# Feed-forward inside attention: the x chain one step later, its scales behind the output sum, and gate and up weights rounded while x arrives

## The chip, the cores and the metric

The kernel is one program on one core of a Trainium2 chip. The metric is the device time of one execution in microseconds (us); less is better. TensorE (PE), VectorE (DVE), ScalarE (ACT), GpSimd (POOL) and the DMA queue issued by SyncE (SP) each run their own instructions in their written order and meet at semaphores.

## What is computed

A pre-norm network of two layers. The change touches the first layer only, which adds causal attention with 16 heads and a feed-forward layer whose operands are rounded block by block to FP4:

```
x  = inputs                                  # 4 x 1024 tokens x 128
xn = layernorm(x)
x  = x + attention(xn) + ffn(xn)

attention: QKV = xn @ Wqkv.T + b; S = exp(QK^T/8 - max) / (sum + ghost), causal; (S @ V) @ Wo.T + bo
ffn:       gate = q(x) @ q(w_gate).T; y = q(x) @ q(w_up).T
           h = silu(gate) * y;  out = q(h) @ q(w_down).T
q(v):      per block of 16: scale = max(max|v|/6, 1e-12); round v/scale to {0,.5,1,1.5,2,3,4,6}; times scale
```

The second layer (eight layers of linear attention and a mixture of experts) follows and stays as it is.

## The kernel before, in words

**First block** (`first_norm`, lines 154 to 306). The four batches of x arrive by DMA into `resid`, with the feed-forward weights (`w_rows`, `wd_rows`) and later the attention weights (`w_raw`) on the same queue. Per batch DVE takes the statistics (L275, L278), POOL inverts the root (L200 to L203), ACT normalises chunks of 512 tokens (L245), PE transposes them into one of four PSUM banks (L227), ACT keeps the high half of the split (L251) and DVE the low half (L288). A bank is reused once its low half is out, so chunk c waits for the low half of chunk c-4. DVE's written order is: statistics of the four batches, with the low halves of the batch before between them; then the FP4 rounding of gate and up weights (ten linked instructions on 768 columns, L101 to L113); the last two low halves; the rounding of the down weights (352 columns); at last the low half of the attention weights (L306), which needs ACT's `w_hi` (L260). Attention begins when all engines have left this block (L532 is its first matmul).

**Attention** (`attention`). A turn t is one batch and one pair of heads; there are 32. In a turn PE works on two of them at once: scores, exponentials and values of turn t, and projection, row maxima and V of turn n = t + 1. A turn is cut into steps; step s holds score units 2s and 2s+1 of t (`scores`, L569 to L575), two rows of Q K^T of n for the maxima (`rows`, L546 to L555), and values of t (`values`, L587). V is projected for two head pairs at once, so only in turns whose n is even (steps 3 and 4); 15 turns with scores have it, called turns with V here.

PE writes rows, projections, denominators (`denominators`, L595), turned maxima (`turn_neg`, L602), V, output and all feed-forward results into two slots of `work`, which `fills` hands out in turn, one after the other, in the order of the program:

```
        for t in range(-1, TURNS + 1):
            for fill in fills(t):
                self.place[fill] = turn % 2, self.filled[turn % 2]
```

Each fill therefore waits until the reader of the fill two before it has released the slot. Row maxima are released by DVE (`maxes`, L821), V by `keep_v` (L859, DVE), output by `add_out` (L876, DVE), denominators by ACT's logarithm (L739).

One token tile of the feed-forward layer rides along in each turn, a chain over four engines: ACT normalises the tile (L748); DVE makes its block scales (`ffn_scale_x`, L879 to L883, four linked instructions); POOL divides (`ffn_divide_x`, L1003); DVE masks the exponent (`ffn_binades_x`, L886, L887); POOL rounds and scales back (`ffn_round_x`, L1008 to L1012); PE transposes (`ffn_turn_x`, L631); ACT keeps it (`ffn_keep_x`, L754); PE multiplies by gate and up (`ffn_up`, L637); ACT copies (`ffn_keep_up`, L759); DVE clamps the gate (`ffn_clamp`, L902); ACT makes the sigmoid; POOL multiplies (`ffn_gate`, `ffn_h`); then the same rounding for h (`ffn_scale_h`, `ffn_divide_h`, `ffn_binades_h`, `ffn_round_h` L918/L919, `ffn_scale_back_h` L1032), `ffn_turn_h` (L645) and `ffn_down` (L653) on PE, and `ffn_add` (L925).

POOL's own work is the sum of the exponentials (`total`, L983 to L998), unit by unit; the feed-forward pieces are put behind numbered units.

## Time and profile before

| | us |
|---|---|
| median of 3 runs (lowest to highest) | 2441.18 (2436.02 to 2444.81) |
| the profiled execution | 2442.11 |
| its span, first to last instruction | 2440.3 |
| first block, to attention's first matmul | 61.1 |
| attention, to about | 1370 |

Over the span PE is busy 2195.6 us (90%), DVE 1753.7 (72%), POOL 1592.5 (65%), ACT 1499.9 (61%); the mean granted TensorE clock is 0.968 of full speed. The page's slices show PE at nine tenths or more from the second slice to the end of attention. Matmul ends are modelled and overlap, so PE's idle time is read from its waits.

### The profile page before, as it was taken

Reading aid. Unit: us, or ns where it says so; the run is one execution under the profiler, and the core shown is the slowest. Engines: PE = TensorE matmul, PEld = TensorE weight load, DVE = VectorE, ACT = ScalarE, POOL = GpSimd, SP = SyncE. Lnnn points to the kernel's source line nnn. Section 1 sums busy time; section 2 is a strip of 40 time slices with the busy share of each in tenths; the row PEclk is TensorE's granted clock in tenths of the full one; section 3 lists DMA queues with packets and bytes.
Section 4 is the critical chain, followed back from the end, with each engine's and each line's share of the span. In section 5 each row is a group of like instructions: output and inputs, shape, how many; then the busy total and the mean of one; then the engine's idle time right before and its main releaser. Section 6 shows DMA issues by size and latency. Waiting matters only on the chain. (4 is left out here: it accounts for less than half of the span.)

```text
span 2440.3 us, 42533 instructions
## 1 busy us (share of the span) xinstructions
PE 2195.6 (90%) x13914; PEld 1446.7 (59%) x13914; DVE 1753.7 (72%) x4355; ACT 1499.9 (61%) x2635; POOL 1592.5 (65%) x1756
## 2 busy tenths in 40 slices
PE   1999999999999999999999847999999999996994
PEld 1666666666666656665666525666666666664773
DVE  5666666666666666666666456888888888884995
ACT  3444544544454445444544456888888888896883
POOL 4457665665656566656565635888788788884564
PEclk9999999999999999999999978999999999998997
DMA  2200000000000000000000010000000000000554
GB/s 88 109 3 2 3 3 3 3 3 2 2 3 2 3 2 4 2 3 2 3 1 1 1 53 6 15 15 16 14 15 17 11 18 16 7 7 19 159 161 142
DMA packets 59061, 57.51 MB, mean 24 GB/s; under 512 B 9953, under 2 KB 44193, under 8 KB 58721
## 3 DMA queue, kind: packets, MB, share of 16 engines
q1 hardware_dynamic: 52800, 42.54, 5.9%
q0 software_dynamic: 4992, 10.30, 1.3%
q10 hardware_dynamic: 1056, 2.10, 0.3%
q8 instruction: 102, 1.67, 0.3%
q14 instruction: 111, 0.90, 0.1%
HBM read 36.31 MB, written 18.60 MB: 23 GB/s over the span
## 5 line engine op out<-in xcount | busy, mean ns | idle before, releaser
L725 ACT ACTIVATE probT<-score_t 128x512 f32<-128x512 f32 (+3 forms) x768 | 335.1, 488 | 609.1 <-PE score_t L575 604.9
L991 POOL TENSOR_TENSOR prob_sum<-prob_sum,probT 128x1024 f32<-128x1024 f32 (+3 forms) x256 | 421.1, 1645 | 73.0 <-ACT probT L725 56.8
L587 PE MATMUL av<-probT,v_sb 128*64 128x512 f32 (+3 forms) x1536 | 302.0, 516 | 0.0
L821 DVE TENSOR_REDUCE neg_part<-work 128x2 f32<-128x1024 f32 (+3 forms) x256 | 250.0, 1018 | 59.7 <-PE work L555 57.5
L998 POOL TENSOR_TENSOR prob_sum<-probT 128x768 f32<-128x768 f32 x64 | 134.9, 2108 | 158.1 <-ACT probT L725 158.1
L1615 PE MATMUL l_bank<-l_h,l_w 128*128 128x512 f32 x512 | 230.4, 593 | 1.0 <-ACT l_x L1719 1.0
L1747 DVE TENSOR_SCALAR l_xhat<-l_bank,l_mv,l_rstd 128x128 f32<-128x128 f32 x512 | 173.2, 401 | 47.1 <-POOL l_rstd L1507 42.9
L1664 ACT ACTIVATE l_h<-l_bank,l_col 128x512 f32<-128x512 f32 x256 | 175.3, 686 | 23.6 <-PE l_bank L1582 22.6
L587 PEld LDWEIGHTS av<-probT,v_sb 128*64 128x64 f32 x1536 | 98.9, 140 | 149.0 <-issue 105.4
L821 DVE TENSOR_REDUCE neg_max<-work 128x2 f32<-128x256 f32 (+3 forms) x128 | 103.3, 826 | 106.6 <-PE work L555 106.6
L1579 PE MATMUL l_bank<-l_x_hi,l_w_hi 128*128 128x512 f32 x256 | 156.4, 611 | 1.2 <-ACT l_h L1664 0.7
L569 PE MATMUL score_t<-q_high,k_high 64*128 64x512 f32 (+3 forms) x768 | 153.7, 393 | 3.4 <-ACT probT L725 3.4
L983 POOL TENSOR_SCALAR_AFFINE_SELECT probT<-probT 128x256 f32<-128x256 f32 x256 | 104.8, 410 | 76.4 <-ACT probT L725 76.3
L1507 POOL TENSOR_TENSOR l_rstd<-l_var,l_power 128x4 f32<-128x4 f32 x128 | 146.6, 1145 | 10.7 <-POOL l_var L1503 0.2
L555 PE MATMUL work<-k_high,q_low 64*128 64x512 f32 (+3 forms) x768 | 153.2, 389 | 0.0
L1982 POOL DMA_INDIRECT parts<-e_y_rows,e_to_row x92 | 100.8, 1096 | 74.0 <-ACT e_y_rows L2062 52.3
L1615 PEld LDWEIGHTS l_bank<-l_h,l_w 128*128 128x128 f32 x512 | 92.5, 190 | 93.1 <-issue 91.7
L546 PE MATMUL work<-k_high,q_high 64*128 64x512 f32 (+3 forms) x768 | 136.1, 345 | 2.1 <-DVE k_low L850 1.0
L548 PE MATMUL work<-k_low,q_high 64*128 64x512 f32 (+3 forms) x768 | 135.8, 344 | 0.0
L571 PE MATMUL score_t<-q_high,k_low 64*128 64x512 f32 (+3 forms) x768 | 134.7, 343 | 0.0
L575 PE MATMUL score_t<-neg_row,ones_r 64*128 64x512 f32 (+3 forms) x768 | 134.2, 342 | 0.0
L573 PE MATMUL score_t<-q_low,k_high 64*128 64x512 f32 (+3 forms) x768 | 133.8, 341 | 0.0
(301 smaller groups left out, 6092.6 us busy)
## 6 DMA issues: line engine op xcount, KB each, us to landing
e_w_raw<-in_e_w SPq DMA_DIRECT2D x46, 256.0 KB
sorted_rows<-sink SPq DMA_DIRECT2D x1, 6072.0 KB, 19.1
e_rows<-sorted_rows SPq DMA_DIRECT2D x23, 264.0 KB, 3.4
l_w<-in_l_w SPq DMA_DIRECT2D x16, 256.0 KB, 2.9
resid<-in_x SPq DMA_DIRECT2D x4, 512.0 KB, 7.4
ffn_x_raw<-in_x SPq DMA_DIRECT2D x32, 64.0 KB, 1.8
out<-resid SPq DMA_DIRECT2D x8, 256.0 KB, 2.3
w_raw<-in_wqkv SPq DMA_DIRECT2D x1, 1536.0 KB, 8.2
```

Of the source, the lines that this page charges most:

```text
L546: pe.matmul(to[h], q_hi[half(h), par, q], k_hi[half(h), par, key], start=True, stop=False)
L555: ins = pe.matmul(to[h], q_lo[half(h), par, q], k_hi[half(h), par, key], start=False, stop=True)
L569: pe.matmul(to[h], k_hi[half(h), par, key], q_hi[half(h), par, q], start=True, stop=False)
L587: ins = pe.matmul(av[half(h), c0:CH], v_sb[:, t // 2 % 2, j, t % 2 * P + h * DH:t % 2 * P + h * DH + DH], probT[:, n % RING, h, c0:CH], st ...
L725: act.activation(probT[:, n % RING, h, c0:CH], st[:, (2 * n + h) % 3, c0:CH], ACT.Exp, scale=SCALE)\
L821: slots.release(dve.tensor_reduce(to.rearrange("p h a -> p (h a)"), work[:, slots.at("rows", n, r), :, 0:width], AX.X, ALU.max, negate=Tru ...
L991: pool.tensor_tensor(to, to, slot, ALU.add).then_inc(summed.sem, 1)
L1507: pool.tensor_tensor(rstd[s][:, r, :], var[s][:, r, :], power[:], ALU.pow).then_inc(rs[s].sem, 1)
L1579: pe.matmul(to[:], w1_hi[u][:, w], x1_hi[:, r, :], start=True, stop=False)
L1615: ins = pe.matmul(bank[SHORT][:], w2_sb[u_(m)][:, f, :], h[:, f, :], start=(f == 0), stop=(f == FC - 1))
L1664: act.activation(h[:, f, :], bank[F1 + f % 2][:], ACT.Gelu_apprx_tanh, bias=one(m, BF + f))\
L1747: ins = dve.tensor_scalar(xhat[s][:, r, at], b_[:, at], mv[s][:, r, t, 0:1], rstd[s][:, r, t:t + 1], ALU.subtract, ALU.mult)
```

## The change

Two parts, in instructions that all exist already; none is added or dropped.

In the first block DVE rounds the gate and up weights right after the statistics of the first batch, then takes the statistics of the other three, then two low halves, the rounding of the down weights and the other six low halves. PE turns the gate and up weights ahead of chunk 2.

In attention, DVE's `ffn_scale_x` goes from step 4 to the end of step 5, behind `add_out`; `ffn_binades_x` from the end of step 5 to behind the maxima of rows 0 and 1 of the next turn; `ffn_clamp` from step 3 to step 4. PE's `ffn_turn_x` and `ffn_up` and ACT's copies of them go one step later (1 to 2, 2 to 3), with the table of fills; ACT's sigmoid from step 4 to 5. POOL's pieces go to other units: `ffn_round_x` from 11 to 1 of the next turn, `ffn_divide_x` from 10 to 11, `ffn_h` from 9 to 0 of the next turn, `ffn_gate` from 7 to 9, `ffn_divide_h` from 3 to 4, `ffn_scale_back_h` from 6 to 7.

```diff
--- before.py
+++ after.py
@@ -219,17 +219,21 @@
 
         @block.tensor
         def _(pe):
+            def turn_weights():
+                pe.wait_ge(wlinks.sem, FP4_LINKS + 2)
+                for j in range(6):
+                    pe.transpose(bank[GATE + j // 3][:, j % 3 * P:(j % 3 + 1) * P], wq_rows[:, j, :], k.ident[:])\
+                      .then_inc(wturned.sem, 1)
+
             pe.wait_ge(k.made.sem, CONSTANTS)
             for c in range(CHUNKS):
+                if c == 2:
+                    turn_weights()
                 pe.wait_ge(normed.sem, c + 1)
                 hold(pe, lo_kept, c - 3)
                 for t in range(TC):
                     ins = pe.transpose(bank[c % 4][:, t * P:(t + 1) * P], xn[:, c % 4, t, :], k.ident[:])
                 ins.then_inc(turned.sem, 1)
-            pe.wait_ge(wlinks.sem, FP4_LINKS + 2)
-            for j in range(6):
-                pe.transpose(bank[GATE + j // 3][:, j % 3 * P:(j % 3 + 1) * P], wq_rows[:, j, :], k.ident[:])\
-                  .then_inc(wturned.sem, 1)
             pe.wait_ge(wlinks.sem, 2 * FP4_LINKS + 2)
             for j, (at, w) in enumerate(IC):
                 pe.transpose(bank[DOWN][0:w, j * P:(j + 1) * P], wdq_rows[:, at:at + w], k.ident[:])\
@@ -291,17 +295,17 @@
             wchain = Chain(dve, wlinks)
             wchain.link(dve.memset(w_rows[96:P, 2, :], 0.0))
             wchain.link(dve.memset(w_rows[96:P, 5, :], 0.0))
-            for b in range(BATCH):
-                statistics(b)
-                if b:
-                    low_half(2 * b - 2)
-                    low_half(2 * b - 1)
+            statistics(0)
             dve.wait_ge(raw.loaded, 96)
             quantize_weights(w_rows[:].rearrange("p t d -> p (t d)"), wq_rows[:].rearrange("p t d -> p (t d)"),
                              6 * D // QB)
-            low_half(CHUNKS - 2)
-            low_half(CHUNKS - 1)
+            for b in range(1, BATCH):
+                statistics(b)
+            low_half(0)
+            low_half(1)
             quantize_weights(wd_rows[:], wdq_rows[:], INNER // QB)
+            for c in range(2, CHUNKS):
+                low_half(c)
             dve.wait_ge(w_split.sem, 1)
             dve.tensor_tensor(raw.w_lo[:], w_raw[:], raw.w_hi[:].bitcast(F32), ALU.subtract)
 
@@ -392,12 +396,11 @@
     steps = [
         [("rows", t, 10)] * lives(t) + [("rows", t, 11)] * lives(t)
         + [("qk", n, 0), ("qk", n, 1)] * lives(n),
-        [("rows", n, 0), ("rows", n, 1)] * lives(n) + [("neg", t, 1)] * lives(t) + [("den", t - 1, 1)] * lives(t - 1)
-        + [("ffn_x", n)] * lives(n),
-        [("rows", n, 2), ("rows", n, 3)] * lives(n) + [("ffn_up", n)] * lives(n)
+        [("rows", n, 0), ("rows", n, 1)] * lives(n) + [("neg", t, 1)] * lives(t) + [("den", t - 1, 1)] * lives(t - 1),
+        [("rows", n, 2), ("rows", n, 3)] * lives(n) + [("ffn_x", n)] * lives(n)
         + [("out", t - 1, 1)] * second(t - 1),
         [("rows", n, 4), ("rows", n, 5)] * lives(n) + [("den", t, 0)] * lives(t)
-        + [("v", n, 0)] * (lives(n) and n % 2 == 0),
+        + [("ffn_up", n)] * lives(n) + [("v", n, 0)] * (lives(n) and n % 2 == 0),
         [("rows", n, 6), ("rows", n, 7)] * lives(n) + [("neg", n, 0)] * lives(n)
         + [("ffn_h", t)] * lives(t) + [("v", n, 1)] * (lives(n) and n % 2 == 0),
         [("rows", n, 8), ("rows", n, 9)] * lives(n) + [("ffn_down", t)] * lives(t) + [("out", t, 0)] * second(t),
@@ -685,9 +688,9 @@
                         denominators(t, 0)
                     if step == 4 and then:
                         turn_neg(n, 0)
-                    if step == 1 and then:
+                    if step == 2 and then:
                         ffn_turn_x(n)
-                    if step == 2 and then:
+                    if step == 3 and then:
                         ffn_up(n)
                     if step == 4 and now:
                         ffn_turn_h(t)
@@ -792,8 +795,6 @@
                     exps(t, 3)
                 if lives(t - 1):
                     invert(t - 1, 1)
-                if then:
-                    ffn_keep_x(n)
                 if lives(t + 2):
                     ffn_normalise(t + 2)
                 for step in range(2, 6):
@@ -801,14 +802,16 @@
                         exps(t, 2 * step)
                         exps(t, 2 * step + 1)
                     if step == 2 and then:
-                        ffn_keep_up(n)
+                        ffn_keep_x(n)
                     if step == 2 and now:
                         copy_av(t, 0)
                     if step == 3 and now:
                         invert(t, 0)
+                    if step == 3 and then:
+                        ffn_keep_up(n)
                     if step == 4 and now:
                         ffn_keep_h(t)
-                    if step == 4 and then:
+                    if step == 5 and then:
                         ffn_sigmoid(n)
 
         @block.vector
@@ -926,7 +929,6 @@
                                                 work[:, slots.at("ffn_down", m), 0, 0:P], ALU.add), "ffn_down", m)
 
             ffn_scale_x(0)
-            ffn_binades_x(0)
             for t in range(-1, TURNS + 1):
                 n, now, then = t + 1, lives(t), lives(t + 1)
                 if now:
@@ -938,6 +940,8 @@
                     keep_low(n, 1)
                     maxes(n, 0)
                     maxes(n, 1)
+                if then:
+                    ffn_binades_x(n)
                 if now:
                     spread_neg(t, 1)
                     ffn_scale_h(t)
@@ -965,12 +969,10 @@
                         ffn_binades_h(t)
                     if step == 3 and now:
                         ffn_round_h(t)
-                    if step == 3 and then:
+                    if step == 4 and then:
                         ffn_clamp(n)
-                    if step == 4 and lives(t + 2):
+                    if step == 5 and lives(t + 2):
                         ffn_scale_x(t + 2)
-                    if step == 5 and lives(t + 2):
-                        ffn_binades_x(t + 2)
 
         @block.gpsimd
         def _(pool):
@@ -1033,23 +1035,22 @@
                     .then_inc(hq_done.sem, 1)
 
             ffn_divide_x(0)
-            ffn_round_x(0)
             for t in range(-1, TURNS):
                 for u in range(UNITS):
                     if lives(t):
                         total(t, u)
-                    if u == 3 and lives(t):
+                    if u == 0 and lives(t):
+                        ffn_h(t)
+                    if u == 1 and lives(t + 1):
+                        ffn_round_x(t + 1)
+                    if u == 4 and lives(t):
                         ffn_divide_h(t)
-                    if u == 6 and lives(t):
+                    if u == 7 and lives(t):
                         ffn_scale_back_h(t)
-                    if u == 7 and lives(t + 1):
+                    if u == 9 and lives(t + 1):
                         ffn_gate(t + 1)
-                    if u == 9 and lives(t + 1):
-                        ffn_h(t + 1)
-                    if u == 10 and lives(t + 2):
+                    if u == 11 and lives(t + 2):
                         ffn_divide_x(t + 2)
-                    if u == 11 and lives(t + 2):
-                        ffn_round_x(t + 2)
 
 
 def second_norm_and_routing(nc, k, router_w, router_b, prefetch):
```

In the changed kernel line numbers are four higher in most of the first block (the transposes of x, L227, become L235), three higher in `attention`, and two higher in POOL's part.

DVE late in a turn with V, before (L859 keep_v, L879 to L883 x scales, L821 maxima, L925 and L876 the two sums into `resid`, L886/L887 x binades):

```order
L859 TENSOR_TENSOR v_sb<-work,bv_b 128x1024
L879 TENSOR_REDUCE ffn_x_max<-ffn_x 128x8
L881 TENSOR_SCALAR ffn_x_scale<-ffn_x_max 128x8
L882 RECIPROCAL ffn_x_inverse<-ffn_x_scale 128x8
L883 TENSOR_SCALAR ffn_x_inverse<-ffn_x_inverse 128x8
L821 TENSOR_REDUCE neg_part<-work 128x2 x2
L925 TENSOR_TENSOR resid<-resid,work 128x128
L876 TENSOR_TENSOR resid<-resid,work 128x512
L886 TENSOR_SCALAR ffn_x_tmp<-ffn_x_tmp 128x128
L887 TENSOR_SCALAR ffn_x_tmp<-ffn_x_tmp 128x128
L821 TENSOR_REDUCE neg_part<-work 128x2 x2
L833 TENSOR_TENSOR neg_max<-neg_part 128x8
```

And now:

```order
L862 TENSOR_TENSOR v_sb<-work,bv_b 128x1024
L905 TENSOR_SCALAR ffn_sigmoid<-ffn_gate_up 128x352
L824 TENSOR_REDUCE neg_part<-work 128x2 x2
L928 TENSOR_TENSOR resid<-resid,work 128x128
L879 TENSOR_TENSOR resid<-resid,work 128x512
L882 TENSOR_REDUCE ffn_x_max<-ffn_x 128x8
L884 TENSOR_SCALAR ffn_x_scale<-ffn_x_max 128x8
L885 RECIPROCAL ffn_x_inverse<-ffn_x_scale 128x8
L886 TENSOR_SCALAR ffn_x_inverse<-ffn_x_inverse 128x8
L824 TENSOR_REDUCE neg_part<-work 128x2 x2
L836 TENSOR_TENSOR neg_max<-neg_part 128x8
L837 CAST neg_cols<-neg_max 128x2x4
```

The scales no longer stand between V and the maxima of rows 8 and 9; one clamp does, and the scales stand behind the output sum, where the binades were.

PE in the middle of the same turn, before (L595 the denominators, L587 values; `work_free0` and `work_free1` are the two slots):

```order
L569 MATMUL score_t<-q_high,k_high 128x512 [waits exped]
L569 MATMUL score_t<-q_high,k_high 128x512
L571 MATMUL score_t<-q_high,k_low 128x512 x2
L573 MATMUL score_t<-q_low,k_high 128x512 x2
L575 MATMUL score_t<-neg_row,ones_r 128x512 x2
L595 MATMUL work<-prob_sum,ones 64x512 [waits probs_summed,work_free0]
L595 MATMUL work<-prob_sum,ones 64x512
L587 MATMUL av<-probT,v_sb 64x512 [waits av_out,exped]
L587 MATMUL av<-probT,v_sb 64x512
```

And now:

```order
L572 MATMUL score_t<-q_high,k_high 128x512 [waits exped]
L572 MATMUL score_t<-q_high,k_high 128x512
L574 MATMUL score_t<-q_high,k_low 128x512 x2
L576 MATMUL score_t<-q_low,k_high 128x512 x2
L578 MATMUL score_t<-neg_row,ones_r 128x512 x2
L598 MATMUL work<-prob_sum,ones 64x512 [waits probs_summed,work_free1]
L598 MATMUL work<-prob_sum,ones 64x512
L640 MATMUL work<-wguT,ffn_x_turned 128x352 [waits work_free0]
L640 MATMUL work<-wguT,ffn_x_turned 128x352
L590 MATMUL av<-probT,v_sb 64x512 [waits av_out,exped]
```

The gate and up matmul (L640) stands behind the denominators instead of ahead of this stretch, and waits for the other slot.

POOL over the end of a turn and the start of the next, before (L1003 x divide, L1008 to L1012 x rounding, L1022 h, L983 to L998 the sums):

```order
L1022 TENSOR_TENSOR ffn_gate_up<-ffn_gate_up,ffn_sigmoid 128x352
L983 AFFINE_SELECT probT<-probT 128x2x128
L991 TENSOR_TENSOR prob_sum<-prob_sum,probT 128x2x256
L1003 TENSOR_TENSOR ffn_x_tmp<-ffn_x,ffn_x_inverse 128x128
L983 AFFINE_SELECT probT<-probT 128x2x128
L991 TENSOR_TENSOR prob_sum<-prob_sum,probT 128x2x128
L1008 TENSOR_TENSOR ffn_x_tmp<-ffn_x_tmp 128x128
L1010 TENSOR_TENSOR ffn_x_tmp<-ffn_x_tmp 128x128
L1012 TENSOR_TENSOR ffn_x_tmp<-ffn_x_tmp,ffn_x_scale 128x128
L983 AFFINE_SELECT probT<-probT 128x2x128 x2
L997 COPY prob_sum<-probT 128x2x128
L998 TENSOR_TENSOR prob_sum<-probT 128x2x384
```

And now:

```order
L985 AFFINE_SELECT probT<-probT 128x2x128
L993 TENSOR_TENSOR prob_sum<-prob_sum,probT 128x2x128
L1005 TENSOR_TENSOR ffn_x_tmp<-ffn_x,ffn_x_inverse 128x128
L985 AFFINE_SELECT probT<-probT 128x2x128
L1024 TENSOR_TENSOR ffn_gate_up<-ffn_gate_up,ffn_sigmoid 128x352
L985 AFFINE_SELECT probT<-probT 128x2x128
L999 COPY prob_sum<-probT 128x2x128
L1000 TENSOR_TENSOR prob_sum<-probT 128x2x384
L1010 TENSOR_TENSOR ffn_x_tmp<-ffn_x_tmp 128x128
L1012 TENSOR_TENSOR ffn_x_tmp<-ffn_x_tmp 128x128
L1014 TENSOR_TENSOR ffn_x_tmp<-ffn_x_tmp,ffn_x_scale 128x128
L985 AFFINE_SELECT probT<-probT 128x2x128
```

The x rounding left its place ahead of the turn's first mask for one behind unit 1, and h came to the turn's first unit.

## Rows read from the trace of the kernel before

**Rows 1.** Windows by stage: length, PE, PEld, DVE, ACT, POOL busy, PEclk, DMA, GB/s.

```profile
100.00:1370.00 1270.00, 1210.77 (x9556) 783.77 (x9554) 839.58 (x1310) 619.17 (x1287) 797.36 (x825) 0.98 0.01 3
```

**Rows 2.** Who PE waited for, 100 to 1370 us: total, times, longest.

```profile
PE work L653 <- DVE neg_part L821: 35.6, 31, 2.2
PE work L602 <- DVE neg_part L821: 9.7, 15, 0.7
```

**Rows 3.** Timeline of PE, line 653 in seven turns; start, length, idle before.

```profile
117.67 0.93 PE L653 MATMUL work<-wdT,ffn_h_turned 128*128 128x128 f32 x6 [0.22 <-DVE neg_part L821]
...
282.24 0.94 PE L653 MATMUL work<-wdT,ffn_h_turned 128*128 128x128 f32 x6 [0.22 <-DVE neg_part L821]
...
323.94 0.93 PE L653 MATMUL work<-wdT,ffn_h_turned 128*128 128x128 f32 x6 [2.14 <-DVE neg_part L821]
...
363.74 0.94 PE L653 MATMUL work<-wdT,ffn_h_turned 128*128 128x128 f32 x6 [0.22 <-DVE neg_part L821]
...
405.45 1.65 PE L653 MATMUL work<-wdT,ffn_h_turned 128*128 128x128 f32 x6 [2.15 <-DVE neg_part L821]
...
448.27 0.93 PE L653 MATMUL work<-wdT,ffn_h_turned 128*128 128x128 f32 x6 [0.22 <-DVE neg_part L821]
...
1363.05 0.93 PE L653 MATMUL work<-wdT,ffn_h_turned 128*128 128x128 f32 x6 [0.22 <-DVE neg_part L821]
```

**Rows 4.** Busy time by stretch around the third of these waits.

```profile
405.40:408.00 2.60, 2.55 (x10) 1.71 (x12) 1.15 (x2) 0.00 (x0) 2.43 (x5) 0.50 0.00 0
```

**Rows 5.** Timeline of DVE late in a turn with V.

```profile
736.93 0.28 DVE L879 TENSOR_REDUCE ffn_x_max<-ffn_x 128x8 f32<-128x128 f32 x1
...
737.78 1.63 DVE L883 TENSOR_SCALAR ffn_x_inverse<-ffn_x_inverse 128x8 f32<-128x8 f32 x1
...
739.32 2.08 DVE L821 TENSOR_REDUCE neg_part<-work 128x2 f32<-128x1024 f32 x2
```

**Rows 6.** Timeline of PE, DVE and POOL in the middle of that turn.

```profile
717.66 1.45 PE L637 MATMUL work<-wguT,ffn_x_turned 128*128 128x352 f32 x4
...
719.06 2.40 POOL L998 TENSOR_TENSOR prob_sum<-probT 128x1024 f32<-128x1024 f32 x1 [5.07 <-ACT probT L725]
...
719.25 2.41 DVE L887 TENSOR_SCALAR ffn_h_tmp<-ffn_h_tmp 128x352 f32<-128x352 f32 x1
...
721.80 1.56 DVE L821 TENSOR_REDUCE neg_part<-work 128x2 f32<-128x1024 f32 x2
...
723.09 1.08 PE L595 MATMUL work<-prob_sum,ones 128*64 128x512 f32 x4
...
729.63 0.34 DVE L902 TENSOR_SCALAR ffn_sigmoid<-ffn_gate_up 128x352 f32<-128x352 f32 x1
```

**Rows 7.** Timeline of the first block, and one row of its DMA issues.

```profile
3.87 0.43 SPq L2264 DMA_DIRECT2D bias_b<-in_wo_bias  x1
...
21.05 1.65 ACT L245 ACTIVATE n_x<-resid,n_shift,rstd 128x128 f32<-128x128 f32 x4 [7.15 <-POOL n_shift L203]
...
28.85 1.65 ACT L245 ACTIVATE n_x<-resid,n_shift,rstd 128x128 f32<-128x128 f32 x4 [3.65 <-POOL n_shift L203]
...
39.42 0.94 DVE L101 TENSOR_REDUCE w_block_max<-w_rows 128x48 f32<-128x768 f32 x1
...
42.02 2.76 ACT L260 ACTIVATE w_hi<-w_raw 128x3072 fp32r<-128x3072 f32 x1
...
48.03 1.90 DVE L110 TENSOR_TENSOR w_fp_tmp<-w_fp_tmp 128x768 f32<-128x768 f32 x1
...
49.96 0.96 DVE L111 TENSOR_TENSOR w_fp_tmp<-w_fp_tmp 128x768 f32<-128x768 f32 x1
...
57.45 3.36 DVE L306 TENSOR_TENSOR w_lo<-w_raw,w_hi 128x3072 fp32r<-128x3072 f32 x1
...
61.11 0.77 PE L532 MATMUL work<-x_hi,w_hi 128*128 128x512 f32 x1 [2.75 <-PEq L151]
...
bias_b<-in_wo_bias SPq DMA_DIRECT2D x1, 64.0 KB, 5.3
```

## The prediction

> **What bounds the kernel now.** I read the busy time by stage first. In attention PE is busy 1210.8 of 1270 us, DVE 840 and POOL 797 [rows 1]: PE sets the pace there, and time can come only from what PE waits for or from its clock. So the waits of PE come next: the longest are 35.6 us before the down matmul of line 653, in 31 turns, and 9.7 us before the turned maxima of line 602, in 15 [rows 2]. The timeline of line 653 splits the first: 0.22 us in a turn without V, 2.14 or 2.15 in one with V [rows 3]; 15 x 2.14 + 16 x 0.22 = 35.6, so it is the same in every turn. The matmul waits for its slot, and the slot for DVE's maxima of row 8. They began at 739.32, because DVE was at the x scales from 736.93 on; one link of these, over 8 columns, lasted 1.63 us, where the reduction over 128 columns took 0.28 [rows 5].
>
> The same rows show the clock. From 282.24 to 363.74, two turns, is 81.50 us; from 363.74 to 448.27 it is 84.53 [rows 3], with the same wait in both. After the first wait the down matmuls took 0.93 us, after the second 1.65 [rows 3], and PE got 0.50, the lower level of 1.2 GHz, though it had work [rows 4]. Between the first and the last of the 31 lie 1245.38 us, or 15 pairs of turns. At 81.50 each they would take 1222.5: the lower clock costs 22.9 us.
>
> In the first block PE matters little. Its end is DVE's: the rounding of gate and up weights from 39.42, the rest, and the low half of the attention weights from 57.45, after which attention begins at 61.11 [rows 7].
>
> **First block.** The ten links of the rounding took 12.5 us: 39.42 to 51.9, the ninth starting at 49.96 [rows 7]. They now start when the last small load has landed, 3.87 + 5.3 = 9.2. Five of the ten are as wide as the ninth, 0.96 us when nothing disturbs, so 7 us is the least; 12.5 is the most I have a row for. I take 10, since POOL still runs beside it, in shorter pieces than its adds of 512 columns. So it ends at 19.2, and the second batch's statistics wait behind it. I allow 5.3 us from there to ACT's chunk 2 (an estimate: the 7.8 us from one batch to the next, 21.05 to 28.85, hold statistics, root and the wait for low halves), so ACT starts it at 24.5 in place of 21.05. From then on the statistics no longer wait for low halves. Of the 7.8 us a batch, ACT idled 3.65; it needs 4.15. Before, ACT came to the attention weights at 42.02, that is 21.05 + 2 x 7.8 + 5.4; now at 24.5 + 2 x 4.15 + 5.4 = 38.2. Then 2.76 for the high half, 3.36 for the low half and 0.3 to leave the block: 44.6, a gain of 16.5 us. If the x chain gets no faster, 42.02 + 6.4 = 48.4, a gain of 12.7; with the rounding at 7 us, 19.5. The rounding of the down weights lies beside ACT's normalising; if POOL doubles it, the transposes of chunk 6 come some 2 us late, which the bounds hold.
>
> A row bears on this: the link of 768 columns at 48.03 took 1.90 beside POOL's adds, the one at 49.96, with them gone, 0.96 [rows 7]; that DVE is held up by POOL is shown, the reverse is not. The Trainium skill (SBUF — State Buffer, "Who interferes with whom") says that a VectorE instruction with two SBUF inputs and a GpSimd instruction that reads SBUF share a port pair as an exclusive lock, and that the one that issues first blocks the other. By that the rounding, now beside POOL's constants, would hold these up too, with the second batch's root queued behind them, and the gain would be nearer 12.7 than 16.5.
>
> **The scales out of step 4.** After V, DVE now does one clamp, 0.34 us [rows 6], and goes to the maxima of row 8: from some 737.25 in place of 739.32. Two maxima take 2.08 together [rows 5], the wider one, which releases the slot, some 1.1: 738.4. PE would have been ready at 740.59 - 2.16 = 738.4 by the wait. So about 0.1 is left: 15 x (2.14 - 0.1) = 30.6 us gained. The 0.22 of the other turns stays: there PE's own row 8 comes last. The clamp also leaves the place ahead of row 6, which shortens the 0.65 before line 602 by some 0.25: 15 x 0.25 = 3.8 gained.
>
> **Gate and up behind the denominators.** This one costs. In turns with V the second link of the h binades took 2.41 us, since POOL's add had begun 0.2 earlier; the maxima of row 4 began only at 721.80 and released their slot near 722.9; PE's denominators followed at 723.09 without a wait [rows 6]. The gate and up matmul at 717.66 (1.4 us) used to stand ahead; now it stands behind, so PE is ready at 721.7. DVE and POOL hang on the scores ahead of it and gain only the 0.3 us of the transpose that also moved. So PE waits until some 722.8: 1.1 us, 15 x 1.1 = 16.5 lost. From below: nothing, if the link isn't caught; from above the whole 1.4 and a little, 21. I take 1.1, as link and add stand to one another as before. In turns without V the output sum comes ahead of the binades and POOL's add is over by then: no cost.
>
> **Clock.** With the 2.14 us gone the largest wait of PE is that 1.1, and nothing in the rows shows a fall after a shorter one: 22.9 gained, at worst nothing.
>
> **At no cost.** POOL's x rounding behind unit 1 pushes units 2 and 3 back by about 1.5 us; POOL idles 5.07 ahead of unit 5's add [rows 6], which covers it. The x binades now stand ahead of the turned maxima on DVE, some 0.5 us; PE's scores of unit 4 need these, and values of two units on PE cover them. Without that cover it is 31 x 0.5 = 15.5. The x scales behind the output sum, about 1 us, have PE's first scores and row 10 as cover; where that fails is the last rival. ACT's copies move with PE's matmuls; its normalising, and so SP's loads, stay.
>
> **Sum.** -16.5 - 30.6 - 3.8 + 16.5 - 22.9 = -57.3 us, from 2442.1 of the profiled execution: **2385**. That execution is 0.9 above the median, which I neglect.
>
> **Rivals.**
> *The clock keeps falling.* The two waits left in a turn with V (1.1 and 0.4) come to 1.5 where they were 2.8. For it: of two equal waits one was followed by the lower clock, one not [rows 3, 4], so length alone doesn't decide. Against: turns without V, with their short waits, show none. Then 2385 + 22.9 = 2408. The Trainium skill (TensorE: Matmul & The Clock Gate, "A second HAM failure mode: psum-queue depth-cycling") tells of a kernel whose clock kept oscillating on short, frequent idle times between groups of matmuls; it is this rival's rule, and the turns without V speak against it. Chance 0.17.
> *No wait at the denominators*, the link not being caught: 2385 - 16.5 = 2369. Chance 0.12.
> *The clamp is caught instead.* It reads and writes SBUF beside POOL's adds, as the link of 1.63 us did [rows 5]. Then line 653 waits as before, the clock falls as before, and only the first block and line 602 gain against the denominators: 2442.1 - 16.5 - 3.8 + 16.5 = 2438, no change. Against: by then POOL will mostly be waiting for this clamp itself. Chance 0.07.
> *Slower: the scales at the turn's end.* If POOL's sums catch two of the four links, each 1.4 us over, the chain ends late and holds the maxima of row 10, for whose slot PE's projection waits. From some 0.6 us behind row 10 (an estimate) it costs; at 2 us in 31 turns, 62, and waits so long keep the clock falling: 2385 + 62 + 23 = 2470. Against: after the output sum POOL has little left but the divide that waits for these scales. Chance 0.06.
>
> **How the numbers follow.** The forecast keeps 0.58. Its own range, first block 12.7 to 19.5 and the denominators 0.6 to 1.6 us, is 2374 to 2396. With the first two rivals, their bounds and the 0.5 us waits that I put at nothing, 2364 to 2418; outside lie the last two, 0.13, and tails. A measurement tells from no change about 0.3%, 7.3 us. Faster by more: 0.58 + 0.17 + 0.12 = 0.87; the same 0.07; slower 0.06.
>
> **What would show it.** First matmul of attention near 44.6; the wait before the down matmul 0.3 us or less in turns with V; a new wait of some 16 us in all before the denominators, in 15 turns; pairs of turns of 80.3 us, all alike; clock 1.00 throughout attention. A down matmul that still waits 2 us, a projection that waits at the start of each turn, or pairs that differ by 3 us would make the prediction wrong.

## The result

| us | before | after |
|---|---|---|
| median (lowest to highest) | 2438.6 (2433.05 to 2444.81) | 2377.69 (2375.18 to 2380.06) |
| runs | 4 | 4 |
| profiled execution, span | 2440.3 | 2374.3 |
| first matmul of attention | 61.11 | 44.15 |
| first to last down product, 15 pairs of turns | 1245.38 | 1200.17 |
| mean granted clock | 0.968 | 0.978 |

The ratio is 0.9749, with a 95% interval of 0.9721 to 0.9778: faster by 2.5%. Run again later (e10), the changed kernel took 2379.36 us against 2439.05 (0.9755, 0.9742 to 0.9768). By the medians the change gains 60.9 us, by the spans of the two profiled executions 66.0: the one of before lies 3.5 us above its median, the one of after 1.6 below. The terms below are read from these two executions.

### The profile page after: what moved, and what is told of

The parts are those of the page before. It is cut to its first block and busy times, and to the rows that moved or that the text cites. A ratio compares the mean times of both kernels' runs of the same rounds, so it can differ in the third digit from the quotient of the medians.

```text
span 2374.3 us, 42501 instructions
## 1 busy us (share of the span) xinstructions
PE 2169.1 (91%) x13914; PEld 1433.7 (60%) x13914; DVE 1745.6 (74%) x4355; ACT 1495.1 (63%) x2635; POOL 1594.5 (67%) x1756
## 5 line engine op out<-in xcount | busy, mean ns | idle before, releaser
L993 POOL TENSOR_TENSOR prob_sum<-prob_sum,probT 128x1024 f32<-128x1024 f32 (+3 forms) x256 | 415.9, 1624 | 51.3 <-ACT probT L728 28.0
L590 PE MATMUL av<-probT,v_sb 128*64 128x512 f32 (+3 forms) x1536 | 288.4, 496 | 0.0
L985 POOL TENSOR_SCALAR_AFFINE_SELECT probT<-probT 128x256 f32<-128x256 f32 x256 | 120.0, 469 | 71.9 <-ACT probT L728 71.9
L1983 POOL DMA_INDIRECT parts<-e_y_rows,e_to_row x92 | 94.4, 1026 | 77.6 <-ACT e_y_rows L2063 56.0
```

The lines of the kernel that those rows point to most:

```text
L590: ins = pe.matmul(av[half(h), c0:CH], v_sb[:, t // 2 % 2, j, t % 2 * P + h * DH:t % 2 * P + h * DH + DH], probT[:, n % RING, h, c0:CH], st ...
L993: pool.tensor_tensor(to, to, slot, ALU.add).then_inc(summed.sem, 1)
L1983: pool.indirect_dma_start(k.parts[:, :], bass.IndirectOffsetOnAxis(ap=to_row[:, u, t:t + 1], axis=0), ys[:, u % 2, t, :], None).then_inc(l ...
```

## The profile after

First attention by stage, the row that answers to [rows 1] (length, PE, PEld, DVE, ACT, POOL busy, PEclk, DMA share, GB/s):

```profile
100.00:1310.00 1210.00, 1173.41 (x9436) 760.80 (x9436) 823.37 (x1301) 609.10 (x1272) 792.72 (x820) 1.00 0.01 3
```

The clock is 1.00 throughout (PEclk is the third figure from the end, here and in the stretches below). Whom PE waited for in attention (60 to 1320 us; total us, times, longest), answering to [rows 2]:

```profile
PE work L598 <- DVE neg_part L824: 12.6, 15, 0.8
PE work L648 <- DVE neg_part L824: 8.3, 31, 0.3
PE work L605 <- DVE neg_part L824: 6.2, 16, 0.4
PE work L656 <- DVE neg_part L824: 3.6, 16, 0.2
```

Line 656 is the down matmul, 653 before. Its 35.6 us are 3.6 now, and its waits have become 16: the turns with V have none. The turned maxima (602, now 605) went from 9.7 us in 15 waits to 6.2 in 16, that is from 0.65 to 0.39 each. The denominators (598) are new, 12.6 us or 0.84 in each turn with V. The row of line 648 is no part of the change: the kernel before has the same wait at its line 645, 8.3 us. Down matmuls on PE's timeline (start, length, idle before), answering to [rows 3]:

```profile
99.36 0.94 PE L656 MATMUL work<-wdT,ffn_h_turned 128*128 128x128 f32 x6 [0.23 <-DVE neg_part L824]
...
139.59 0.94 PE L656 MATMUL work<-wdT,ffn_h_turned 128*128 128x128 f32 x6
...
179.40 0.94 PE L656 MATMUL work<-wdT,ffn_h_turned 128*128 128x128 f32 x6 [0.23 <-DVE neg_part L824]
...
259.36 0.93 PE L656 MATMUL work<-wdT,ffn_h_turned 128*128 128x128 f32 x6 [0.23 <-DVE neg_part L824]
...
339.38 0.94 PE L656 MATMUL work<-wdT,ffn_h_turned 128*128 128x128 f32 x6 [0.22 <-DVE neg_part L824]
...
419.40 0.93 PE L656 MATMUL work<-wdT,ffn_h_turned 128*128 128x128 f32 x6 [0.23 <-DVE neg_part L824]
...
1299.53 0.93 PE L656 MATMUL work<-wdT,ffn_h_turned 128*128 128x128 f32 x6 [0.23 <-DVE neg_part L824]
```

The pairs are 80.04, 79.96, 80.02 and 80.02, and (1299.53 - 99.36) / 15 = 80.01. Before, some were 81.50 and others 84.53. The new wait comes about as the prediction had it; in the middle of a turn with V, DVE, POOL and PE show:

```profile
199.10 2.46 POOL L1000 TENSOR_TENSOR prob_sum<-probT 128x1024 f32<-128x1024 f32 x1 [1.73 <-ACT probT L728]
...
199.34 2.42 DVE L890 TENSOR_SCALAR ffn_h_tmp<-ffn_h_tmp 128x352 f32<-128x352 f32 x1
...
201.67 1.54 DVE L824 TENSOR_REDUCE neg_part<-work 128x2 f32<-128x1024 f32 x2
...
202.94 1.08 PE L598 MATMUL work<-prob_sum,ones 128*64 128x512 f32 x4 [0.84 <-DVE neg_part L824]
```

The link is caught by POOL's add (it takes 2.42 us in place of 0.34 while the add runs), the maxima start behind it, and the denominators stand until their slot is free.

The first block on DVE, POOL, ACT and PE, answering to [rows 7]:

```profile
9.30 0.95 DVE L101 TENSOR_REDUCE w_block_max<-w_rows 128x48 f32<-128x768 f32 x1 [1.88 <-DMA bias_b<-in_wo_bias]
...
16.95 0.96 DVE L113 TENSOR_TENSOR wq_rows<-w_fp_tmp,w_scale 128x768 f32<-128x768 f32 x1
...
19.62 0.64 DVE L282 BATCH_NORM_AGGREGATE mean_var<-n_stats 128x2 f32<-128x6 f32 x8
...
39.88 3.97 DVE L310 TENSOR_TENSOR w_lo<-w_raw,w_hi 128x3072 fp32r<-128x3072 f32 x1 [1.96 <-ACT w_hi L264]
```

```profile
11.90 4.20 POOL L333 TENSOR_SCALAR_AFFINE_SELECT tile_mask<-tile_mask 128x512 f32<-128x512 f32 x4
...
20.98 0.25 POOL L200 TENSOR_SCALAR n_var<-mean_var 128x8 f32<-128x8 f32 x1
...
30.76 9.86 POOL L217 TENSOR_TENSOR resid<-resid,bias_b 128x512 f32<-128x512 f32 x8
```

```profile
23.65 1.65 ACT L249 ACTIVATE n_x<-resid,n_shift,rstd 128x128 f32<-128x128 f32 x4 [9.72 <-POOL n_shift L203]
...
37.09 2.75 ACT L264 ACTIVATE w_hi<-w_raw 128x3072 fp32r<-128x3072 f32 x1
...
44.15 0.77 PE L535 MATMUL work<-x_hi,w_hi 128*128 128x512 f32 x1 [6.96 <-PEq L151]
```

The rounding runs from 9.30 to 17.91, ACT comes to the attention weights at 37.09 in place of 42.02, and attention begins 16.96 us earlier. The fourfold selection of `tile_mask` on POOL took 4.20 us beside the rounding (3.75 to 4.21 in the experiments with this first block); in the kernel before, with DVE at other work, this:

```profile
11.80 2.97 POOL L329 TENSOR_SCALAR_AFFINE_SELECT tile_mask<-tile_mask 128x512 f32<-128x512 f32 x4
```

**Where the time went**, by span: up to the first matmul -16.96; from there to the first down product -1.35; 15 pairs -45.2; behind them -2.5. Together -66.0.

## The experiments

**The first block alone, and the attention alone.** e1 is the kernel before with the first block's part of the diff, e2 the changed kernel with that part taken back.

> The first block of the change with attention as it was before. My theory (first block 17 us, PE's waits 22 us, clock 23 us): about 2422 us, first matmul of attention at 44 us, the wait of 2.14 us before the down matmul in all 15 turns with V, and pairs of turns of 81.5 to 84.5 us with the clock falling in most of them. Rival, the clock depends on when attention starts and not on the wait: all pairs near 81.5 us and about 2399 us.

> The new order in attention with the first block as it was. My theory: about 2394 us, first matmul at 61 us, pairs of turns of 80.0 us, clock 1.00 throughout attention, 0.84 us before the denominators. Rival, the clock depends on when attention starts: it falls in some turns here, and the time is 2400 to 2417 us.

e1: 2418.08 us, ratio 0.9933 (0.9908 to 0.9958). e2: 2396.88, 0.9848 (0.9816 to 0.9881). In e1 the first matmul stands at 44.06, the waits are those of before, and the pairs of unlike length are there again; its down matmuls in three turns with V:

```profile
142.70 0.94 PE L657 MATMUL work<-wdT,ffn_h_turned 128*128 128x128 f32 x6 [2.15 <-DVE neg_part L825]
...
224.18 1.65 PE L657 MATMUL work<-wdT,ffn_h_turned 128*128 128x128 f32 x6 [2.15 <-DVE neg_part L825]
...
308.54 1.41 PE L657 MATMUL work<-wdT,ffn_h_turned 128*128 128x128 f32 x6 [2.15 <-DVE neg_part L825]
```

81.48 and 84.36 us lie between them; the 15 pairs take 1245.6, where 15 x 81.48 = 1222.2: the lower clock costs 23.4 us, as before. In e2 attention begins at 61.13, the pairs are 80.0 and the clock is 1.00. The clock's share thus belongs to the attention part and not to the time at which attention starts. The two parts add up within the intervals: 0.9933 x 0.9848 = 0.978, against 0.975; in the spans of the profiled executions they gain 19.2 and 45.9 us, together 65.1 of 66.0. Which of the reorderings in the first block gives what was not tried.

The falls of the clock are not scattered: in e1 the pairs come in the order 81.5, 84.5 and 83.1 us five times over. A pair is thus 1.6 or 3.0 us longer, or not at all, though the wait is the same in all of them. What sets this order stayed open.

**The x scales back in step 4.** e3 puts one line of the change back:

```diff
-                    if step == 5 and lives(t + 2):
+                    if step == 4 and lives(t + 2):
                         ffn_scale_x(t + 2)
```

> The change with the x scales alone back in step 4 (behind the clamp). My theory, the scales ahead of the maxima of row 8 make the wait and the wait makes the clock fall: the wait before the down matmul is back at 2 us or more in the turns with V, the clock falls in most of them, 2377.7 + 15 x 2.2 + some 20 = about 2430 us. Rival, the wait costs and the clock has another cause: 2377.7 + 33 = 2411 us with clock 1.00. Second rival, the place of the scales doesn't matter: 2378 us.

2431.71 us, ratio 0.9996 (0.998 to 1.0011): with this one line back, nothing is left of the whole gain. e3 still has the new first block, so its attention is slower than the old one: e1, with the same first block and the old attention, took 2418.08. The wait is there again, but of another form. In PE's waits (60 to 1310 us) and on DVE's timeline, in a turn without V:

```profile
PE work L656 <- DVE neg_part L824: 43.4, 29, 1.5
```

```profile
182.29 1.61 DVE L871 TENSOR_TENSOR av_sb<-av_raw,rden 128x512 f32<-128x512 f32 x1
183.82 0.54 DVE L905 TENSOR_SCALAR ffn_sigmoid<-ffn_gate_up 128x352 f32<-128x352 f32 x1
184.28 0.27 DVE L882 TENSOR_REDUCE ffn_x_max<-ffn_x 128x8 f32<-128x128 f32 x1
184.59 1.54 DVE L884 TENSOR_SCALAR ffn_x_scale<-ffn_x_max 128x8 f32<-128x8 f32 x1
...
186.93 2.08 DVE L824 TENSOR_REDUCE neg_part<-work 128x2 f32<-128x1024 f32 x2
```

In the kernel before a link of the scales is caught in turns without V too, but it did no harm there (the down matmul at 780.32 waited 0.22 us):

```profile
775.68 0.68 DVE L868 TENSOR_TENSOR av_sb<-av_raw,rden 128x512 f32<-128x512 f32 x1
776.28 0.28 DVE L879 TENSOR_REDUCE ffn_x_max<-ffn_x 128x8 f32<-128x128 f32 x1
776.59 2.04 DVE L881 TENSOR_SCALAR ffn_x_scale<-ffn_x_max 128x8 f32<-128x8 f32 x1
```

In e3, with POOL's pieces where the change puts them, `av_sb` ahead of the scales takes 1.61 us and the clamp stands there as well, so that the scales end late in these turns too. All turns wait 1.5 us, and not 15 of them 2.2. The total came as expected, its parts did not: some 40 us of waiting where 33 were expected, and 11 of clock where 20 were. That the sum fits is luck. Pairs are 82.8 us or 84.4. From 103.76 to 1274.16 lie 14 pairs, 1170.4 us against 14 x 82.8 = 1159.2: the lower clock costs 11.2. In one of the dearer pairs the clock was, by stretch:

```profile
146.00:148.00 2.00, 2.00 (x10) 0.79 (x10) 0.56 (x2) 0.05 (x1) 1.06 (x2) 0.73 0.00 0
148.00:150.00 2.00, 2.00 (x9) 1.02 (x5) 0.00 (x0) 0.00 (x0) 0.00 (x0) 0.50 0.00 0
150.00:152.00 2.00, 2.00 (x17) 1.83 (x18) 0.30 (x1) 0.00 (x0) 0.00 (x0) 0.92 0.00 0
```

PE was busy all the time there; the wait had ended at 145.47.

**Where the old wait stood, idle reductions.** e5 and e6 are the changed kernel with two or four reductions of `tile_mask`, whose results nobody uses, on DVE ahead of the maxima of row 8 in turns with V:

```diff
+                    if step == 4 and now and then and n % 2 == 0:
+                        pad(2)
```

> The change with two idle reductions of 512 columns (some 0.55 us each, reading a constant) on DVE ahead of the maxima of row 8, in turns with V alone; they compute nothing that is used. They make a wait of about 1.1 us at the old place, half of the old one. My theory, the clock falls after long waits only: 15 x 1.1 = 16 us more than the change, about 2394 us, clock 1.00. Rival, any late row 8 makes the clock fall: 2405 to 2417 us.

> The same with four idle reductions, a wait of about 2.2 us as before the change, with the rest of the change in place. My theory: 15 x 2.2 = 33 us for the wait and about 23 us for the clock, 2377.7 + 56 = about 2433 us, with pairs of turns of unequal length. Rival, the clock fell for another reason in the kernel before (the order of POOL or of gate and up): 33 us alone, 2411 us, all pairs alike.

e5: 2408.09 us, 0.9887 (0.9862 to 0.9913). e6: 2444.77, 1.0038 (1.002 to 1.0056). A reduction took 0.70 us where 0.55 was expected, so the waits came out longer than planned, 1.46 and 2.90 us, and both times lie above the 2394 and 2433 of the theory. e5's lies in the range of its rival, and its clock does fall in some turns; e6's rival, all pairs alike, is out. Two turns of e5 and one of e6, on PE's timeline:

```profile
223.99 0.94 PE L658 MATMUL work<-wdT,ffn_h_turned 128*128 128x128 f32 x6 [1.46 <-DVE neg_part L826]
...
386.92 1.54 PE L658 MATMUL work<-wdT,ffn_h_turned 128*128 128x128 f32 x6 [1.45 <-DVE neg_part L826]
```

```profile
142.18 1.65 PE L658 MATMUL work<-wdT,ffn_h_turned 128*128 128x128 f32 x6 [2.90 <-DVE neg_part L826]
```

and the clock behind these three waits, by stretch:

```profile
223.90:225.90 2.00, 1.92 (x12) 1.22 (x14) 1.19 (x3) 0.69 (x2) 1.28 (x3) 1.00 0.00 0
386.90:388.90 2.00, 1.98 (x8) 1.54 (x10) 1.12 (x2) 0.62 (x2) 1.20 (x3) 0.54 0.00 0
```

```profile
142.10:144.70 2.60, 2.52 (x10) 1.69 (x12) 1.17 (x3) 0.00 (x0) 0.00 (x0) 0.50 0.00 0
```

Waits of equal length, 1.46 us, are followed by the full clock in ten pairs and by the lower level in five; the five come every third or fourth pair. The table puts the kernels together; the cost of the clock is the length of the pairs less 15 (e3: 14) times that of a pair without a fall:

| kernel | wait before a down matmul | pair without a fall | pairs with a fall | cost of the clock |
|---|---|---|---|---|
| after, e2 | none with V (0.84 at the denominators) | 80.01 | none | 0 |
| e5 | 1.46 with V | 81.45 | 5 of 15 | 8.2 |
| e3 | 1.5 in every turn | 82.8 | 7 of 14 | 11.2 |
| before | 2.15 with V | 81.50 | 10 of 15 | 22.9 |
| e6 | 2.90 with V | 82.9 | 11 of 15 | 23 |

The wait itself is paid in full: 15 x (82.9 - 80.01) = 43 us in e6, where 2.90 x 15 = 43.5. The clock comes on top, more the longer the wait, up to some 23 us. Against the changed kernel, e5's 15 pairs are 29.8 us longer: 15 x 1.44 = 21.6 of waiting and 8.2 of clock. The waits at the denominators (0.84) and the turned maxima (0.39) stand in e3, e5 and e6 too. With them a turn with V waits about 2.7 us in e5 and, with 0.65 at the turned maxima, 2.8 in the kernel before, at a cost of 8.2 against 22.9; so the sum of a turn's waits alone doesn't decide.

**The h binades away from the maxima of row 4.** e4 moves the two links behind these maxima (`ffn_binades_h` from step 2 to step 3); e7 also puts the h rounding right behind them, ahead of `keep_v` and the maxima of row 6:

```diff
+                    if step == 3 and now:
+                        ffn_binades_h(t)
+                        ffn_round_h(t)
...
-                    if step == 2 and now:
-                        ffn_binades_h(t)
-                    if step == 3 and now:
-                        ffn_round_h(t)
```

> The change with the two links of the h binades behind the maxima of rows 4 and 5 instead of ahead of them, so that POOL's add can't hold the maxima. My theory: the 0.84 us before the denominators goes, 15 x 0.84 = 12.6 us, about 2365 us. Rival, the wait goes elsewhere (V's release, the turned maxima): 2374 to 2380 us.

> The fourth experiment with the two links of the h rounding also moved, ahead of V's release, where DVE waits for V anyway. My theory: the maxima of row 6 come a microsecond earlier and the 0.39 us before the turned maxima go too, 15 x 0.39 = 6 us: 2362 - 6 = about 2356 us. Rival: POOL's adds hold the two links, V's release comes late and the time is that of the fourth experiment or worse, 2362 us or more.

e4: 2362.0 us, 0.9711 (0.968 to 0.9742); e7: 2359.19, 0.9695 (0.9664 to 0.9726). PE's waits in e4, then in e7:

```profile
PE work L648 <- DVE neg_part L824: 8.3, 31, 0.3
PE work L605 <- DVE neg_part L824: 6.2, 16, 0.4
PE work L656 <- DVE neg_part L824: 3.6, 16, 0.2
```

```profile
PE work L648 <- DVE neg_part L824: 8.4, 31, 0.3
PE work L656 <- DVE neg_part L824: 3.6, 16, 0.2
```

The 12.6 us before the denominators are gone in e4, and in e7 also the 6.2 before the turned maxima. Pairs are 79.12 and 78.78: 15 x 0.89 = 13.4 and 15 x 1.23 = 18.4 us less than in the changed kernel, about the waits that went. That e7 is faster than e4 rests on these pairs; the intervals of the two times overlap, and e7 came 3 us above the 2356 expected. In e4's trace the links are still caught (1.96 and 2.46 us), but nobody waits for them there. So the new wait was the change's price, and the place of two links decides it.

**The attention weights earlier.** e8 is e7 with ACT's high half of `w_raw` ahead of its chunk 2, on a semaphore of its own, and DVE's low half behind the first four low halves of x instead of all eight. e9 is e8 with the last four of POOL's eight bias additions moved into the turn before the first feed-forward product. e10 is the changed kernel as it is, beside e9.

```diff
+                if c == 2:
+                    act.wait_ge(raw.w_loaded, 16)
+                    act.activation(raw.w_hi[:], w_raw[:], ACT.Copy).then_inc(w_split.sem, 1)
```

> The seventh kernel with one thing more in the first block: ACT splits off the high half of the attention weights while it waits for the second batch's root, behind a semaphore of that load alone, and DVE makes the low half between the low halves of chunks 3 and 4. My theory: the first block ends with the last low half of x, first matmul near 39 us, 5 us less than the seventh: about 2351 us. Rival: DVE's low half of 3072 columns delays the x chain by as much as it saves: no gain over the seventh.

> The kernel of e8 with the last four of GpSimd's eight bias additions of the first block moved into the attention, behind the rounding of the x chain in the turn before the first feed-forward product; the first block then issues only what it needs itself. Theory (in e8 GpSimd's additions, which ended at 43.73 us against 37.92 of the last low half, held the block): the first matmul moves from 44.1 to about 38.5 us, and the time falls by about 5.5 us against e8, to about 2352. Rival (the additions only move: they hold up the first turns of the attention, or something else than they held the block): the first matmul stays near 44, or the first pairs of turns are longer by as much, and the time stays near 2357.

> The changed kernel once more, as it is, so that the kernels of this call can be read against it on the same chip. Both theories: 2375 to 2380 us, a ratio of 0.975 to the kernel before, the clock at 1.00 in the attention, 0.84 us of waiting at the denominators' product and no fall of the clock behind it.

e8: 2357.27 us, 0.9682 (0.9657 to 0.9707); e9: 2355.37, 0.9657 (0.9644 to 0.9671); e10: 2379.36, 0.9755. In e8 the first matmul stood at 44.08 as in e7, though DVE's last low half ended at 37.92. POOL held the block, as its rows in e8 and in e9 show:

```profile
30.76 12.97 POOL L217 TENSOR_TENSOR resid<-resid,bias_b 128x512 f32<-128x512 f32 x8
```

```profile
30.57 8.08 POOL L217 TENSOR_TENSOR resid<-resid,bias_b 128x512 f32<-128x512 f32 x4
```

In e8 the eight additions took 12.97 us with DVE's low half of the weights beside them, 9.86 in the changed kernel, and ended at 43.73. In e9 the four left end at 38.65, and PE begins at 39.01, 5.07 us earlier. The attention ended 4.41 earlier (the first gate and up product waits 0.73 longer), but the span was only 1.1 shorter: the rest was lost in the last stage.

**The same two once more.** e11 is the kernel of e8, e12 that of e9.

> The kernel of e8 once more, beside that of e9 on the same chip. In e8's trace the stretch from the last down product of the attention to the end took 1045 us, and DVE's rounding of the experts' inner values 0.43 us a piece. Both theories: the same again, 2357 us.

> The kernel of e9 once more. There the first block ended 5.1 us earlier than in e8 and the attention 4.4 us earlier, but the whole span was only 1.1 us shorter: in the last stage, the experts, DVE's rounding took 0.47 us a piece in place of 0.43 and the stretch from the last down product to the end 1048.6 in place of 1045.3. Theory (this belongs to the execution, by how GpSimd's writes there fall against DVE's reads): another execution gives some other length of that stretch, 1044 to 1049, and the median stays 2 to 4 us below e8. Rival (it belongs to the kernel, since its tensors lie elsewhere in SBUF or it arrives at another time): 1048.6 and 0.47 again, and the time 1 to 2 us below e8.

e11: 2360.58 us, 0.9691 (0.9674 to 0.9708); e12: 2352.32, 0.9655 (0.9639 to 0.9672). DVE's rounding in the experts, over its whole stage (number, shortest/median/longest in ns, first and last start), in e8, e11, e9 and e12:

```profile
L2115 DVE CAST e_h_hi<-e_h x92: 416/420/534, 2170.7 to 2315.0; 128x512 fp32r<-128x512 f32 x92
```

```profile
L2115 DVE CAST e_h_hi<-e_h x92: 416/421/549, 2168.5 to 2316.1; 128x512 fp32r<-128x512 f32 x92
```

```profile
L2123 DVE CAST e_h_hi<-e_h x92: 417/422/572, 2164.8 to 2313.6; 128x512 fp32r<-128x512 f32 x92
```

```profile
L2123 DVE CAST e_h_hi<-e_h x92: 414/420/542, 2164.8 to 2309.4; 128x512 fp32r<-128x512 f32 x92
```

From first to last start the stage takes 144.3 and 147.6 us in one kernel, 148.8 and 144.6 in the other; in the changed kernel it is 146.2, and 144.3 in e10, on the same chip as e9. So it varies by some 4 us from execution to execution, whatever the kernel, and e9's lost 3.3 us belonged to its execution. e12 came 8.3 us below e11, more than the 2 to 4 of the theory or the 1 to 2 of the rival; the profiled executions differ by 6.7, of which 3.0 lie in the experts' stage. e12 is the fastest version here, some 23 us below the changed kernel (0.9655 against 0.9749).

## Why the prediction was right

It gave 2385 us, within 2364 to 2418, and faster with 0.87; measured were 2377.69, within its own range of 2374 to 2396 too. Point by point:

- **First block, forecast -16.5, measured -16.96.** The rounding took 8.6 us where I took 10, ACT came to chunk 2 at 23.65 (24.5) and to the attention weights at 37.09 (38.2). That gave 1.1 us; the low half, 3.97 in place of 3.36 beside POOL's additions, gave 0.6 back. The Trainium skill's lock rule (SBUF — State Buffer, "Who interferes with whom") agrees with this trace in the direction that I had no row for: POOL's selection took 4.20 us beside the rounding, 2.97 without. But the gain did not fall to 12.7. POOL's constants ended some 2.6 us later, while DVE had the second batch's means only at 19.62 + 0.64 = 20.26; POOL turned to them at 20.98, so 0.7 us at most was the price. In e1, with the same first block, POOL was done earlier and idled 0.27 us until the means came.
- **Down matmul's wait, forecast -30.6, measured -32.0** (35.6 to 3.6). The 0.1 that I left in each turn with V was not there. e3 confirms the cause, the place of the scales: in its turns with V a chain of scales of 1.5 us between V and row 8 goes with a wait of 1.51.
- **Turned maxima, forecast -3.8, measured -3.9**: 15 x (0.65 - 0.39).
- **Denominators, forecast +16.5, measured +12.6.** The mechanism is as forecast, and e4 shows it by taking it away; 0.84 a turn was mis-sized as 1.1. I had PE ready 0.1 us ahead of the start of the maxima and their slot free 1.1 after it. It was ready at 202.94 - 0.84 = 202.10, 0.43 us behind that start, and the slot came 1.27 after it. This is the largest miss.
- **Clock, forecast -22.9, measured -22.9.** e1 and e2 put it on the attention part. The reason I gave, that no row shows a fall after a wait of 1.1 us, held for 0.84. That there is none after 1.1 is not shown: no kernel here has a wait between 0.84 and 1.46, and in e5 the clock falls in a third of the pairs after 1.46. So it was in part luck that the wait came out shorter than forecast. The first rival, that the clock goes on falling, did not come; its two waits in a turn came to 0.84 + 0.39 = 1.23 us, where it reckoned with 1.5. The psum-queue depth-cycling of the Trainium skill (TensorE: Matmul & The Clock Gate) does not show here, with a clock of 1.00 and some 30 us of short waits left (12.6 + 8.3 + 6.2 + 3.6).
- **Put at nothing.** No wait of PE for the x binades and none at the projection shows among the main waits; the slower rival did not come.
- **Not in the sum: -1.35 and -2.5.** The first, from the first matmul to the first down product, has no single row. The second lies in the experts: from first to last of DVE's roundings there it is 148.9 us in the profiled execution of before and 146.2 in that of after, and e8 to e12 show that it varies between executions of one kernel. It is no gain of the change.

By terms: -16.96 - 32.0 - 3.9 + 12.6 - 22.9 = -63.2, against -57.3 forecast; of the 5.9 between, 3.9 is the denominators. No rival had to be called in.

## What to carry to other kernels

Price a wait of PE twice: its length, and what the clock loses behind it; here 15 waits of 2.15 us cost 32 by themselves and 23 by the clock. A small link on DVE beside a large add on POOL can take seven times its time (2.42 us in place of 0.34), so before moving such links look for the matmul that waits for what is queued behind them: the change freed 32 us that way and lost 12.6, and moving two links once more brought these back. When an edit that should gain moves nothing, as e8's did, look at which queue ends last now.

## What the runs showed of the hardware

- Waits of 1.46 us within stretches in which PE is otherwise busy are followed by the lower clock level in 5 of 15 pairs, waits of 0.84 us in none, and after waits of 2.15 to 2.90 the loss is 23 us in 15 pairs, 10 or 11 of them with a fall. Which of several equal waits is followed by a fall follows a regular order (in e1 one of three is not), whose cause stayed open.
- DVE and POOL slow each other in both directions: POOL's eight additions took 9.86 us or 12.97 by what DVE ran beside them, and DVE's link of 352 columns 0.34 us or, beside POOL's sums, 2.42.
- The experts' stage takes 144 to 149 us from one execution to another, with DVE's rounding at a mean of 0.43 to 0.46 us. A difference of 2 us in this kernel needs several executions. Why it varies was not tried.
